# Reordering the start-up of a patch embedding, recurrence and mixture-of-experts kernel

**Profiler page.** The page is one execution under the profiler, slowest core; times in us unless marked ns, Lnnn a source line. Parts: engine busy times, 40 slices in busy tenths (PEclk is TensorE's granted clock), DMA queues, the critical chain, the costliest instruction groups (busy, mean ns, idle before and its releaser), DMA issues.

```text
span 509.0 us, 8784 instructions
## 1 busy us (share of the span) xinstructions
PE 492.6 (97%) x2982; PEld 322.7 (63%) x2982; DVE 448.2 (88%) x881; ACT 342.9 (67%) x586; POOL 184.1 (36%) x137
## 2 busy tenths in 40 slices
PE   8889999999999999999999999999999999999993
PEld 5565666666667666666666666666666666666652
DVE  1678888989989898998989999999989899999775
ACT  1556766859576785867678586766858676665652
POOL 3220304436161542726144352505345362222133
PEclk9989999999999999999999999999999999999998
DMA  6229292938549292866729294483918476582911
GB/s 141 80 72 221 64 217 68 223 96 189 139 96 216 72 220 64 178 147 131 180 53 221 80 206 121 111 202 91 232 30 192 119 154 143 122 190 56 223 36 32
DMA packets 31067, 69.04 MB, mean 136 GB/s; under 512 B 6720, under 2 KB 10800, under 8 KB 30896
## 3 DMA queue, kind: packets, MB, share of 16 engines
q1 hardware_dynamic: 31024, 68.49, 58.6%
HBM read 60.39 MB, written 8.08 MB: 135 GB/s over the span
## 4 chain that ended last, share of the span: by engine, by line
PE 88%; DVE 3%; DMA 2%; issue 2%; SPq 1%; POOL 1%; ACT 1%; POOLq 0%; DVEq 0%; ACTq 0%
PE pZ L911 38%; PE pO L928 35%; PE pA L863 2%; PE pA L830 2%; PE pA L942 2%; PE pA L853 2%; PE pA L880 2%; DMA gbias<-gate_b 1%; PE pB L892 1%; PE pA L843 1%; PE pB L942 1%; PE pB L880 1%; PE pA L854 1%; POOL inv_std L366 1%; DMA spread<-gates_dram 1%
## 5 line engine op out<-in xcount | busy, mean ns | idle before, releaser
L503 ACT ACTIVATE hexp<-pZ,b1c 128x784 f32<-128x784 f32 x256 | 221.4, 911 | 108.7 <-PE pZ L911 108.7
L928 PE MATMUL pO<-hexp,w2s 128*64 128x392 f32 x1024 | 198.4, 504 | 0.5 <-ACT hexp L503 0.3
L911 PE MATMUL pZ<-xt,w1hi 128*128 128x392 f32 x512 | 188.8, 369 | 0.0
L679 DVE SCALAR_TENSOR_TENSOR prod<-pO,b2c,spread 128x392 f32<-128x392 f32 x256 | 150.0, 621 | 30.1 <-PE pO L928 27.9
L911 PE MATMUL pZ<-xt,w1lo 128*128 128x392 f32 x512 | 174.5, 341 | 0.0
L911 PEld LDWEIGHTS pZ<-xt,w1hi 128*128 128x128 f32 x512 | 96.6, 189 | 46.1 <-issue 19.6
L366 POOL TENSOR_TENSOR inv_std<-var,nhalf 112x7 f32<-112x7 f32 x48 | 81.5, 1705 | 105.2 <-DVE var L569 105.2
L928 PEld LDWEIGHTS pO<-hexp,w2s 128*64 128x64 f32 x1024 | 69.5, 136 | 75.6 <-issue 63.0
L695 DVE TENSOR_TENSOR acc<-acc,prod 128x784 f32<-128x784 f32 x111 | 111.7, 1006 | 0.1
L911 PEld LDWEIGHTS pZ<-xt,w1lo 128*128 128x128 f32 x512 | 97.0, 189 | 0.0
L379 POOL TENSOR_TENSOR h2b<-h2c,bet 112x448 f32<-112x448 f32 x15 | 17.0, 1134 | 162.5 <-DMA h2c<-h_dram 162.5
(11 more groups left out here) (114 smaller groups left out, 501.4 us busy)
## 6 DMA issues: line engine op xcount, KB each, us to landing
spread<-gates_dram SPq DMA_DIRECT2D x126, 392.0 KB, 9.2
h_dram<-h SPq DMA_DIRECT2D x16, 248.1 KB, 2.4
h2c<-h_dram SPq DMA_DIRECT2D x16, 248.1 KB, 8.8
out<-yo SPq DMA_DIRECT2D x15, 196.0 KB, 9.2
xcur<-x_in SPq DMA_DIRECT2D x16, 112.0 KB, 7.9
xcur<-x_in SPq DMA_DIRECT2D x16, 84.0 KB, 8.7
w1f<-w SPq DMA_DIRECT2D x2, 512.0 KB, 5.8
spread<-gates_dram SPq DMA_DIRECT2D x4, 196.0 KB, 3.8
```

Source lines behind the costliest of these rows:

```text
L503: nc.scalar.activation(hexp[u % RING][:, :].rearrange("p (b c) -> p b c", b=2), halves(pZ[u % 2]), ACT.Relu, bias=b1c[:, u:u + 1]).then_in ...
L679: nc.vector.scalar_tensor_tensor(out=prod[q % RING][:, b * HALF:(b + 1) * HALF], in0=halves(pO)[:, b, :], scalar=b2c[:, q:q + 1], in1=spre ...
L911: last = nc.tensor.matmul(halves(pZ[e % 2])[:, b, :], w[:, e, :], xt[par][:, b * HALF:(b + 1) * HALF], start=(k == 0), stop=(k == 1))
L928: last = nc.tensor.matmul(halves(pO)[k * D:(k + 1) * D, b, :], w2s[:, e, :], hexp[e % RING][:, b * HALF:(b + 1) * HALF], start=True, stop= ...
```

**Old kernel.**

- median of 3 runs: 511.21 us (511.07 to 511.43)
- the profiled execution: 511.07 us, its span 509.0 us
- mean granted clock of TensorE: 0.992
- PE matmul busy: 492.6 us (97%)
- DVE busy: 448.2 us (88%)
- ACT busy: 342.9 us (67%)
- POOL busy: 184.1 us (36%)

**Task.**

```
h = patches(x) @ tok_W.T + tok_b                       # 16 x 784 x 64
# recurrence over the 16 steps, on layernorm(h)
hid_t = tanh(layernorm(h)_t @ W_ih.T + b_ih + b_hh + hid_{t-1} @ W_hh.T)
h2 = h + hid
x2 = layernorm(h2)
logits = x2 @ gate_w + gate_b                          # 16 experts
vals, idx = top_k(logits, 2); p = softmax(vals)
expert_e = relu(x2 @ w1[e] + b1[e]) @ w2[e] + b2[e]    # 64 -> 128 -> 64
y = x2 + sum_k p[k] * expert_{idx[k]}
out = h2 + layernorm(y) * gamma + beta
```

**Change tried.** Three edits to the start, and nothing in the later bodies. (1) ScalarE's prologue copies the turned gates (`keep_gt(0)`) ahead of the turned x2 (`keep_xt(0, 0)`), and squares h1 of step 2 ahead of the first relu. (2) VectorE reduces the variance of h1 of step 2 ahead of the second half of centring w2. (3) TensorE drops the 4 fillers ahead of `recur(1)` and runs 5 fillers in place of 3 ahead of `x2_turn(0)`. In body 0 the turn of xn1 of step 2 moves from slot 4 to slot 3, and its recurrence from slot 6 to slot 5. With that, `embed_turn(2)` stands in TensorE's list ahead of `second_layer(0, 0)`, which is issued at the end of slot 3, and `recur(2)` ahead of `second_layer(0, 1)`.

```diff
@@ ACT body
-                    if mix and u == at(t, 3, first=4):
+                    if mix and u == 3:
                         keep_xn1t(t + 2)
-                    if mix and u == at(t, 5, first=6):
+                    if mix and u == 5:
                         new_hidden(t + 2)
@@ ACT prologue
             exp_gap(0)
+            keep_gt(0)
             keep_xt(0, 0)
-            keep_gt(0)
+            square_h1(2, 0)
             relu(0, 0)
-            square_h1(2, 0)
             relu(0, 1)
@@ DVE prologue
             nc.vector.tensor_reduce(w2sum[:, :], w2s[:, :, :], X, ALU.add).then_inc(w2_summed, 1)
+            norm_var(EMBED, 2, 0)
             dve.wait_ge(w2_summed, 1)
             nc.vector.scalar_tensor_tensor(out=w2s[:, :, :], in0=w2sum[:, :].unsqueeze(2).to_broadcast([F, E, D]),
                                            scalar=-1.0 / D, in1=w2s[:, :, :], op0=ALU.mult, op1=ALU.add)\
                 .then_inc(w2_centred, 1)
-            norm_var(EMBED, 2, 0)
@@ PE prologue
             embed_turn(1)
-            keep_busy(4)
             recur(1)
@@ PE prologue
             last.then_inc(b2_turned, 1)
-            keep_busy(3)
+            keep_busy(5)
             x2_turn(0)
```

**After the run.** The edit cost 0.68% of the run time.

The changed kernel took 515.04 us (median of 4 runs, 513.32 to 515.25), the kernel before 511.14 us (510.91 to 511.43) in the same rounds: ratio 1.0068, 95% interval 1.0046 to 1.0091. Timed again in a second session it took 514.1 us (10 runs, 512.96 to 515.51) against 512.11 (26 runs, 510.80 to 514.00): ratio 1.0028 (1.0013 to 1.0044). So it is slower; the size lies between 1.4 us (a ratio of 1.0028 on 512.11 us) and 3.9 us (the first medians' difference). The profiled execution took 513.06 us, with a span of 511.0 us, 2.0 over before.

The account below looks back on a forecast made before the run. TensorE, almost gapless from 29.86 us, was taken to set the end alone; xt's 1.53 us slip and the wait for embed_turn(2) put x2_turn(1) about 2.1 us later, paid in full: 513.2 us expected, between 511.8 and 514.3.

Parts of the forecast that it names:

- a slip at the start is paid in full at the end: TensorE almost gapless from 29.86 us: what pushes x2_turn(1), after its 0.64 us wait at 43.88 us, later is paid in full.
- The slip by the lists: ScalarE and TensorE lists at the start: xt 1.53 us later, first product near 39.4 for 37.30, x2_turn(1) about 2.1 us later.
- the moved turn of step 2: embed_turn(2) ahead of second_layer(0, 0): needs xn1, at 38.14 us once slipped, then four transposes, some 0.5 us.
- a first layer at full clock: Case at the first layer: if the clock stays full, some 1.3 us of low clock are saved, loss about 0.7 us.
- The clock: At the first layer: idle time leaves it at 0.50, as in the old 30 to 33 us stretch.
- The fillers: TensorE's start: they lie in idle time; other side, they keep the clock full and recurrence closes 0.64 us: 510.6 us; faster 0.07.
- The earlier variance of step 2: VectorE's list: wins nothing, as its scaling stays behind the variance of step 1.

**Why the prediction was right in its direction and wrong in its size.**

**Main cause.** ScalarE copied the turned gates ahead of the turned xt. The gates are ready later than xt is, so xt waited for data that it does not need, and with it the first layer, hidden state 1 and the first products. Exchanging these two lines alone in the kernel before gave 514.46 us against 512.11 (ratio 1.0041, 1.0022 to 1.0060); putting them back in the changed kernel left 512.72 against 512.94 (1.0006, 0.9991 to 1.0021). The fastest executions say the same: none of the 30 with the gates copied first, in three kernels, took less than 512.66 us, while the kernel before reached 510.80, the one with only the fillers changed 511.08, the one with only the recurrence's entries moved 511.12 and the changed one with the copies put back 511.67.

Two limits. The interval of the changed kernel's second set (1.0013 to 1.0044) and that of the copies put back (0.9991 to 1.0021) overlap a little and come from two chips. And how much of the exchange's cost is the order itself is not separated: xt's copy started 1.41 us late in the trace in which the gates' copy started when it did before (the changed kernel with its fillers as before), and TensorE's longer wait for xt may change the low clock besides, which is not shown.

**The whole change is read at one point.** Start of the first product (VectorE's first multiplication of an expert's output by the gates) and span, for each kernel traced:

| kernel | first product, us | span, us | difference |
|---|---|---|---|
| before | 37.30 | 509.0 | 471.7 |
| fillers changed alone | 37.40 | 509.3 | 471.9 |
| changed, copies put back | 37.98 | 509.9 | 471.9 |
| changed | 39.12 | 511.0 | 471.9 |
| recurrence of step 2 moved alone | 39.35 | 511.2 | 471.9 |
| copies exchanged alone | 39.57 | 512.4 | 472.8 |
| changed, second trace | 40.75 | 512.6 | 471.9 |
| changed, fillers put back | 41.25 | 513.0 | 471.8 |

The prediction said that a slip at the start is paid in full at the end. It is, to 0.2 us, in seven of eight; in the eighth, with the copies exchanged alone, VectorE waits behind the first product for GpSimd, 0.25 us, and the list behind it is a little longer.

**The slip by the lists: the order right, the sum near by luck.** The prediction had xt wait for the gates' copy, 1.53 us, and the moved turn of step 2 wait for xn1 in front of the second layer; both happened (xt's copy slipped 1.45 us more than the gates' copy did, and TensorE waited 1.09 us for xn1). It put the first product at 39.4 us and x2_turn(1), TensorE's turn of x2 of step 1, 2.1 us late; the changed kernel's first trace has 39.12 and 1.83, and its span is 2.0 longer. But that sum held no change of clock, and the trace has two, which pull in opposite ways. Low clock ahead of the gates' copy made it 0.92 us late, so that xt was 2.37 us late in place of 1.53. And the first layer, at full clock, took 2.99 - 1.69 = 1.3 us less for its first eight matmuls. For a first layer at full clock the prediction had a loss of only 0.7 us; the trace shows that case with 2.0, as the low stretch had not gone but moved ahead.

**The clock: the term that was mis-sized.** The prediction gave the clock one low stretch of some 3 us at the first layer, left there by TensorE's idle time, and allowed only for its absence, worth 1.3 us; its range ended at 514.3 us. The runs measured far more at other places. The wait for xt, 1.38 us, did not bring a low stretch with it in the first trace, where the clock was full from 30.4 us on, while in the changed kernel with its fillers as before the clock fell within that same wait. In that kernel the clock was at 0.50 from about 30.6 to about 40.9 us, and from xt to the first product took 10.91 us against 7.82 at full clock: 3.1 us. In the second trace of the changed kernel it was at 0.50 from about 12 to 25.5 us and everything came 1.6 us later. That is the step that failed: one stretch of the trace before was taken for the rule, although the fall differs from execution to execution. The stretch from 12 us begins ahead of what the change touches, so its start is not the change's doing; the kernel before itself ran from 510.80 to 514.00 us in the second session. The Trainium skill, in "TensorE: Matmul & The Clock Gate" (section "What's actually happening"), states that the gate's window runs freely and does not start with the kernel, so that cold matmuls differ from run to run. By that, a single trace shows one phase of several. The traces here agree: the same program had its low stretch from about 23.5 us in one execution and from 12 us in the other.

**The fillers: right on average, wrong in the trace.** The prediction said they lie in idle time. With only them moved no difference can be told (512.14 us against 512.11, ratio 0.9978 to 1.0009). But at 0.50 the five took 2.50 us in the changed kernel's trace and held the turn of x2 of step 0 to 28.88 us, from 28.00; that delayed the gates' copy too, from 29.93 to 30.85 us.

**The earlier variance of step 2: as forecast in the trace.** The prediction said that it wins nothing. It ended at 33.28 us, and xn1 was still scaled at 36.88 us, behind the variance of step 1. No run has it alone; the kernel with only the copies put back still has it, with the square ahead of the relu and the moved turn, and these together lose nothing that can be told.

**Open.** The changed kernel's median in its first set of runs, 515.04 us, is 3.9 us over before, the second set's, 514.1, is 2.0 over. Of the five executions of the first set, those with a mean clock of 0.987 and 0.991 took 513.1 and 513.3 us, those with 0.982, 0.977 and 0.982 took 515.0 to 515.3. None of the long ones was traced, while the second trace, at 0.981, took 514.65. That the further 1.9 us of the long ones are low clock fits, but is not shown, nor is why the kernel before met no such execution in that set.

**What to carry to other kernels.**

In an engine that works through its list in order, sort entries by when their data is there and by who waits for them; putting the copy that feeds a long transfer first wins nothing when its data comes last, and costs whatever stands behind it. When one engine is full from a point on, follow the start of the first work behind that point: its slip was the whole change in span, to 0.2 us, in seven of eight traces here. And before a range is drawn from one trace's low clock, ask where else in the start it could fall, and take several executions: one trace of the kernel with only the recurrence's entries moved had a span 2.2 us longer, while its 12 executions could not be told from the kernel before.

**What was not expected of the hardware.**

The place and length of TensorE's low stretch in the start differ between executions: about 29.7 to 33.1 us (kernel before), 23.5 to 30.4 and 12 to 25.5 (the changed kernel twice), 30.6 to 40.9 (with the fillers put back). In the last it held on while TensorE was busy for all of the 3.00 us in each of two stretches in a row (33 to 39 us). The five fillers of 512 columns took 2.50 us at 0.50 and 1.43 us at 1.00.

In the first 12 us the granted clock of the profile does not fit the work. The same nine fillers near the start, in the changed kernel's first trace and in its second:

```profile
8.67 4.21 PE L802 MATMUL pO<-busy 128*128 128x512 f32 x9
```

```profile
7.41 2.33 PE L802 MATMUL pO<-busy 128*128 128x512 f32 x9
```

The rows give 1.00 for both. Later in the start nine such fillers took 2.36 us at 1.00 (kernel before, at 18.65 us) and 4.21 us at 0.50 (the second trace, at 21.19 us), so the first nine ran in the first trace as they do at the lower level, and in the second at the full one. The two executions therefore differ before 9 us. In the second the fillers ended at 9.74 us, TensorE then waited 2.39 us for the normalised input, against 0.52 us in the first trace, and near the end of that wait the low stretch from 12 us began.
